# Windowed attention on one core: the v bias as a matmul, and the turned maximum in another bank and place

## The chip, the core and the metric

The kernel runs on one core of a Trainium2 chip. A core has five engines with a queue of their own each: TensorE (PE in the profile, its weight loads PEld), VectorE (DVE), ScalarE (ACT), GpSimd (POOL) and SyncE (SP, which here issues the transfers). They work side by side and hand work over by semaphores. TensorE writes into PSUM, eight banks of 512 fp32 values on each of 128 partitions. The metric is the device time of one execution in microseconds.

## The reference

For x of 4 images with 128 channels and 112 x 112 pixels: a group norm with 32 groups, then a shifted window attention, then the residual.

```python
def reference(x, w_qkv, b_qkv):            # cut
    xs = jnp.roll(_gn(x), (-3, -3), axis=(-2, -1))
    qkv = jnp.einsum('bchw,oc->bohw', xs, w_qkv) + b_qkv[None, :, None, None]
    q, k, v = ...                          # (windows of 7 x 7, 8 heads, 49, 16)
    attn = softmax(einsum('...qd,...kd->...qk', q, k) * hd ** -0.5)
    out = einsum('...qk,...kd->...qd', attn, v)
    return x + jnp.roll(out as image, (3, 3), axis=(-2, -1))
```

Each query's attention weights add up to one. A bias that is added to v therefore arrives in the output as it is.

## The kernel before

**Tiling.** An image is cut into 16 bands of 7 rows, a band into 16 windows of 49 tokens. A *group* is half a band: 8 windows, 392 tokens. There are 4 x 16 x 2 = 128 groups. Heads are kept two by two (32 channels), so there are 4 head pairs. fp32 operands that go through f16 matmuls are split in a high and a low half, and each product is three matmuls.

**Staging.** Every engine runs a function `step(g)`, and the parts in it belong to several groups, as work is pipelined over about five of them. The order of an engine's queue is the order of the code in its `step`; nothing reorders it. A wait holds up all that stands behind it on that engine.

- PE: v projection of g (L708), key sums of g-2 (L766), weighing v by the exponentials of g-2 (L780), q projection of g+1 (L699), row scores of g for the first two head pairs (L723), the turned maximum of g-1 (`turn_max`, L735), the spread of the inverse sums of g-2 (L791), column scores of g-1 (L748, and L755 which subtracts the maximum), row scores of g for the other head pairs (L723), k projection of g+1 (L692).
- ACT: copies k out of PSUM (L354), normalises x of g+2 (L347), high half of the inverse (L382), scales the output's even heads (`evac_even`, L388), copies v (L377), copies q (L359), copies the turned maximum (`evac_neg`, L366), two exponentials of 128x800 (L371).
- DVE: masks q (L558, twice), statistics of the next image where there are any (L485), inverse of the sums and its low half (L570, L575), joins even and odd heads (L582), maximum of the first row scores (L565), low half of q (L550), multiplies by the inverse (L591, writes `mixed`), maximum of the second row scores (L565).
- POOL: adds the v bias to `mixed` (`add_bias`, L291), splits the maximum in two halves (L282, L285), splits k (L273, L275), adds the image and writes the stage (L300), splits x (L263, L265).
- SP: stores a band, loads the same band of the image after next.

**The handovers of interest.** The row scores' maximum goes DVE, POOL (split), PE (L735 turns it from rows into columns), ACT (L366), PE (L755). Row scores of the next group wait for POOL's split of k. The key sums wait for ACT's exponentials. PSUM bank 5 is shared: v is accumulated in it, then the turned maximum is written behind column 392 of it, then the spread inverse over its first 392 columns. So L735 waits for the copy of v, L366 waits for the spread to be done before it reads the bank, L591 and the next v projection wait for L366.

**Around the groups.** Three times, when an image changes, DVE works out the new group norm in small chained operations between its other work (`change_image`). Before the loop a preamble loads the first image, takes its statistics, and makes constants and scaled weights.

Of the kernel before, what the change touches and what calls it, by code (L numbers as in the profile page):

```python
# [17 lines left out]
PC = 2 * HD  # L18
# [17 lines left out]
def window_attention(nc, x, w_qkv, b_qkv, out):  # L36
# [7 lines left out]
    with ctx:  # L44
# [27 lines left out]
        bias = sb("bias", [C, 3])  # L72
        ident = sb("ident", [C, C])
# [39 lines left out]
        bias_added = sem("bias_added")  # L113
# [52 lines left out]
        def _(sp):  # L166
# [12 lines left out]
            load_rows(0, 0, SHIFT, loaded0[PIECES - 1], H - SHIFT)  # L179
            load_rows(1, SHIFT, H - SHIFT, loaded[1], H)  # L180
# [45 lines left out]
        def _(pool):  # L226
# [21 lines left out]
            pool.wait_ge(consts, 15)  # L248
            for a in range(PAIRS):
                for e in range(2):  # L250
                    nc.gpsimd.memset(sum_rows[0:TOK, a, e, :, 2 * a, e], 1.0 / R_SCALE).then_inc(consts, 1)
            for a in range(PAIRS):
                for e in range(2):
                    nc.gpsimd.memset(sum_rows[PITCH:PITCH + TOK, a, e, :, 2 * a + 1, e], 1.0 / R_SCALE).then_inc(consts, 1)
            pool.wait_ge(consts, 31)
# [37 lines left out]
            def add_image(g, t, half):  # L293
                pool.wait_ge(bias_added, g + 1)
# [10 lines left out]
            def step(g, n, par):  # L305
                if live(g - 3):
                    add_bias(g - 3, 1 - par)
# [18 lines left out]
        def _(act):  # L326
# [35 lines left out]
            def evac_neg(g):  # L362
                act.wait_ge(neg_mm, g + 1)
                wait(act, inv_mm, g)
# [25 lines left out]
            def step(g, n, par):  # L390
# [12 lines left out]
                if live(g - 1):  # L403
                    evac_neg(g - 1)
# [21 lines left out]
        def _(dve):  # L426
# [46 lines left out]
            def work_out_scales():  # L473
# [8 lines left out]
                                        ALU.mult).then_inc(scales_ready, 1)  # L482

# [111 lines left out]
            def step(g, n, par, chunks=(), image_at=None, first=None, before=None, after=None):  # L595
# [6 lines left out]
                for chunk in chunks:  # L602
                    take_stats(image_at + chunk * STAT, chunk)
                if live(g - 2):
                    invert(g - 2)
                    low_inverse(g - 2)
                if live(g - 2):
# [66 lines left out]
        def _(pe):  # L674
# [8 lines left out]
            pe.wait_ge(consts, 31)  # L683
# [162 lines left out]
```

## Time and profile before

| | |
|---|---|
| three runs | 947.03, 948.07 and 950.02 us, median 948.07 |
| the profiled execution | 948.07 us, its span 946.0 us |
| instructions | 104,416, of which 46,467 matmuls |
| busy: PE, PEld | 870.3 us (92%), 714.0 us (75%) |
| busy: DVE, ACT, POOL | 758.8 (80%), 666.0 (70%), 741.0 us (78%) |
| TensorE's granted clock | full, but for some stretches at the start, around image changes and at the end |

The span is the time from the first to the last instruction of the program in the profile; what lies around it is about 2 us. The busy time of PE counts a matmul from its start to the modelled end of its passage, and matmuls overlap; what a matmul costs in a stream is the distance between the starts of neighbours. Rows of the timeline are merged where an engine runs the same thing several times ("x64"): then the start is that of the first, and the duration runs to the end of the last.

### The profile page before, as it was taken

The numbers are of one execution on the slowest core, as the hardware profiler recorded it, in microseconds if no ns is written. First come the engines' busy times: TensorE is split into PE (matmuls) and PEld (weight loads), VectorE is DVE, ScalarE is ACT, GpSimd is POOL, SyncE is SP. The second block draws the span as 40 slices with busy tenths as digits, with TensorE's granted clock in tenths as the row PEclk, the third lists the DMA queues.
The fourth block names the chain that finished last, engine by engine and source line by source line (L and its number), as shares of the span: only waits on it lengthen the run. The fifth ranks groups of instructions, "written<-read, shape, count | busy, mean of one in ns | idle before, by whom it ended". The sixth has DMA issues, their size and how long they took to land. (4 is left out here: it accounts for less than half of the span.)

```text
span 946.0 us, 104416 instructions
## 1 busy us (share of the span) xinstructions
PE 870.3 (92%) x46467; PEld 714.0 (75%) x46467; DVE 758.8 (80%) x1399; ACT 666.0 (70%) x1297; POOL 741.0 (78%) x1191
## 2 busy tenths in 40 slices
PE   0579999998999999999999999999899999999974
PEld 0368888887788888887788888888778888888863
DVE  8468888888888888888988888888887878787752
ACT  2357777776777777777677777777667777777742
POOL 1448888887788888888788888888778888888853
PEclk9989999999999999999999999999999999999986
DMA  9402212221211222122121000000000000000001
GB/s 377 176 5 68 63 39 68 68 68 34 68 57 45 68 68 68 34 67 68 34 68 51 34 17 34 34 34 17 34 34 17 34 34 34 17 34 34 34 20 37
DMA packets 29916, 51.96 MB, mean 55 GB/s; under 512 B 3648, under 2 KB 28864, under 8 KB 29760
## 3 DMA queue, kind: packets, MB, share of 16 engines
q1 hardware_dynamic: 29888, 51.59, 15.6%
q8 instruction: 17, 0.28, 0.1%
q14 instruction: 11, 0.09, 0.0%
HBM read 25.89 MB, written 25.69 MB: 55 GB/s over the span
## 5 line engine op out<-in xcount | busy, mean ns | idle before, releaser
L371 ACT ACTIVATE probs_t<-psum,exp_scale 128x800 f32<-128x800 f32 x256 | 223.2, 923 | 133.4 <-PE psum L755 133.4
L565 DVE TENSOR_REDUCE neg_max<-psum 100x16 f32<-100x784 f32 x256 | 249.5, 975 | 56.0 <-PE psum L723 47.0
L291 POOL TENSOR_SCALAR mixed<-mixed,bias 128x392 f32<-128x392 f32 x128 | 161.7, 1264 | 110.2 <-DVE mixed L591 110.2
L723 PEld LDWEIGHTS psum<-k_hi,q_masks 32*128 32x128 f16 x8192 | 177.7, 92 | 56.5 <-issue 52.6
L723 PE MATMUL psum<-k_hi,q_masks 32*128 32x49 f16 x8192 | 200.1, 180 | 13.3 <-issue 10.0
L723 PE MATMUL psum<-k_lo,q_masks 32*128 32x49 f16 x4096 | 184.8, 179 | 0.8 <-issue 0.8
L723 PEld LDWEIGHTS psum<-k_lo,q_masks 32*128 32x128 f16 x4096 | 162.8, 92 | 0.9 <-issue 0.9
L300 POOL TENSOR_TENSOR stage<-mixed,image 128x343 f32 (+7 forms) x256 | 144.1, 582 | 0.4 <-POOL mixed L291 0.4
L347 ACT ACTIVATE xn<-image,shift_c,rstd_c 128x21 f32 (+6 forms) x256 | 132.5, 574 | 8.0 <-DVE shift_c L545 6.2
L748 PE MATMUL psum<-q_masks,k_hi 32*64 32x100 f16 x8192 | 129.8, 221 | 4.1 <-issue 2.6
L780 PE MATMUL psum<-probs_t,v_rows 64*32 64x100 f32 x8192 | 132.2, 254 | 1.1 <-issue 1.1
L766 PE MATMUL psum<-probs_t,sum_rows 128*32 128x49 f32 x8192 | 118.8, 210 | 9.7 <-ACT probs_t L371 2.9
L766 PEld LDWEIGHTS psum<-probs_t,sum_rows 128*32 128x32 f32 x8192 | 104.6, 111 | 28.1 <-issue 24.4
L275 POOL TENSOR_TENSOR k_lo<-k,k_hi 128x392 f16<-128x392 f32 x128 | 116.4, 910 | 10.7
L265 POOL TENSOR_TENSOR xn_lo<-xn,xn_hi 128x392 f16<-128x392 f32 x128 | 116.3, 909 | 10.7
L558 DVE TENSOR_SCALAR q_masks<-q_halves,even_odd 128x800 f16<-128x800 f16 x256 | 119.7, 508 | 0.2
L748 PE MATMUL psum<-q_masks,k_lo 32*64 32x100 f16 x4096 | 112.3, 220 | 2.2 <-issue 2.2
L582 DVE SCALAR_TENSOR_TENSOR summed<-psum,v_scale,even_out 128x392 f32<-128x392 f32 x128 | 80.1, 626 | 40.9 <-ACT even_out L388 40.7
L748 PEld LDWEIGHTS psum<-q_masks,k_hi 32*64 32x64 f16 x8192 | 103.9, 103 | 9.8 <-issue 4.7
L780 PEld LDWEIGHTS psum<-probs_t,v_rows 64*32 64x32 f32 x8192 | 103.3, 106 | 10.2 <-issue 1.4
L708 PE MATMUL psum<-w_hi,xn_hi 128*128 128x128 f16 x512 | 95.0, 223 | 0.0
L708 PE MATMUL psum<-w_hi,xn_lo 128*128 128x128 f16 x512 | 94.9, 223 | 0.0
(112 smaller groups left out, 1824.3 us busy)
## 6 DMA issues: line engine op xcount, KB each, us to landing
out_dram<-stage SPq DMA_DIRECT2D x64, 224.0 KB, 2.1
out_dram<-stage SPq DMA_DIRECT2D x64, 168.0 KB, 1.9
image<-in_x_dram SPq DMA_DIRECT2D x32, 224.0 KB, 2.6
image<-in_x_dram SPq DMA_DIRECT2D x1, 6104.0 KB, 28.5
image<-in_x_dram SPq DMA_DIRECT2D x34, 168.0 KB, 2.6
image<-in_x_dram SPq DMA_DIRECT2D x6, 896.0 KB, 9.5
image<-in_x_dram SPq DMA_DIRECT2D x1, 728.0 KB, 14.6
w_nat<-in_L_conv_w_qkv_dram SPq DMA_DIRECT2D x1, 192.0 KB, 2.6
```

Source lines behind the costliest of these rows:

```text
L275: nc.gpsimd.tensor_tensor(k_lo[:, par, :, 0:TOK], k, k_hi[:, par, :, 0:TOK], ALU.subtract).then_inc(k_split, 1)
L291: nc.gpsimd.tensor_scalar(mixed[:, half, :, :], mixed[:, half, :, :], bias[:, 2:3], None, ALU.add).then_inc(bias_added, 1)
L300: last = nc.gpsimd.tensor_tensor(pixel_view(stage[:, bass.ds(st, BAND)], piece), token_view(mixed[:, half, :, :], piece), pixel_view(image ...
L347: last = nc.scalar.activation(token_view(xn, piece), pixel_view(image[:, bass.ds(at, BAND)], piece), ACT.Identity, bias=shift_c[:, 0:1], s ...
L371: nc.scalar.activation(probs_t[:, 2 * u:2 * u + 2, :, :].rearrange("p h a q -> p h (a q)"), psum[:, COL_BANKS[u], 0:PAIRS * ROWS2], ACT.Ex ...
L558: last = nc.vector.tensor_scalar(both[:, :, e, :], q_halves[:, :, :, :].rearrange("p l w q -> p (l w) q"), even_odd[:, e:e + 1], None, ALU ...
L565: nc.vector.tensor_reduce(neg_max[:, par, 2 * j:2 * j + 2, :], psum[0:ROWS2, ROW_BANKS, 0:GT] .rearrange("p h (w k) -> p h w k", k=TOK), A ...
L708: last = nc.tensor.matmul(psum[:, V_BANK, a * C:(a + 1) * C], xs[:, par, 2 * a:2 * a + 2, :].rearrange("p w k -> p (w k)"), wv[:, 2, :], s ...
L723: last = nc.tensor.matmul(psum[:, ROW_BANKS.start + h - 2 * j, w * TOK:(w + 1) * TOK], q_masks[rows, par, low + w * ROWS2:low + w * ROWS2 ...
L748: nc.tensor.matmul(psum[side, COL_BANKS[h // 2].start + h % 2, a * ROWS2:(a + 1) * ROWS2], k[rows, par, w, :], q_masks[rows, par, low + w ...
L766: last = nc.tensor.matmul(psum[c * PC:(c + 1) * PC, SUM_BANK, SPARE_SUM], sum_rows[:, a, e, :, :, :].rearrange("p t w s -> p (t w s)"), pr ...
L780: last = nc.tensor.matmul(psum[c * PC:(c + 1) * PC, OUT_BANKS.start + s, a * C:a * C + ROWS2], v_rows[side, par, a, c * PC:(c + 1) * PC], ...
```

## The change

1. The v bias. Before, POOL adds it to `mixed` in each group (L291). Now a matmul at the head of each v projection writes it into all 512 columns of the v bank: the stationary operand `ones_rows` has ones in rows 0 and PC (32), the moving operand `bias_rows` the high half of the scaled bias in row 0 and the low half in row PC, read four times over. The twelve v matmuls then accumulate on it. The preamble loads the bias twice (SP), fills the two tiles (POOL) and scales and splits the bias (DVE). POOL's `add_bias` goes, and `add_image` waits for `mixed` itself.
2. The turned maximum goes from bank 5 to bank 0, behind the row scores (columns 400 to 499), and on PE from its place after the first row scores to the one between key sums and weighing. It waits for POOL's split alone; the first row scores wait for ACT's copy of it. ACT makes that copy (L366) two places earlier, before `evac_even`, and no longer waits for the spread. The spread (L791) waits for the copy of v in its place.
3. DVE takes the statistics after the inverse instead of before it.

```diff
-        NEG_BANK, SUM_BANK, QK_BANK, V_BANK, INV_BANK = 5, 3, 4, 5, 5
+        NEG_BANK, SUM_BANK, QK_BANK, V_BANK, INV_BANK = 0, 3, 4, 5, 5
-        SPARE = slice(GT, GT + ROWS2)
+        SPARE = slice(PAIRS * ROWS2, (PAIRS + 1) * ROWS2)
...
+            for row in (0, PC):
+                sp.dma_start(bias_line[row:row + 1, :], b_qkv[2 * C:3 * C].rearrange("(o c) -> o c", o=1)).then_inc(line_loaded, 16)
             load_rows(1, SHIFT, H - SHIFT, loaded[1], H)
...
-            def add_bias(g, half):
+            def add_image(g, t, half):
                 pool.wait_ge(mixed_done, g + 2)
-                pool.sem_inc(waited, 1)
-                nc.gpsimd.tensor_scalar(mixed[:, half, :, :], mixed[:, half, :, :], bias[:, 2:3], None, ALU.add).then_inc(bias_added, 1)
...
             def evac_neg(g):
                 act.wait_ge(neg_mm, g + 1)
-                wait(act, inv_mm, g)
                 wait(act, col_mm, g)
...
                 if live(g - 2):
                     high_inverse(g - 2)
+                if live(g - 1):
+                    evac_neg(g - 1)
                 if live(g - 2):
                     evac_even(g - 2)
...
+                dve.wait_ge(line_loaded, 32)
+                dve.wait_ge(consts, 35)
+                for row in (slice(0, 1), slice(PC, PC + 1)):
+                    chain(nc.vector.tensor_scalar(bias_line[row, :], bias_line[row, :], fit[row, 2:3], X_SCALE, ALU.mult, ALU.mult))
+                    last = nc.vector.tensor_copy(bias_rows[row, :], bias_line[row, :])
+                chain(last)
+                row = slice(PC, PC + 1)
+                nc.vector.tensor_tensor(bias_rows[row, :], bias_line[row, :], bias_rows[row, :], ALU.subtract).then_inc(line_ready, 1)
...
             def scale_rows(g, par):
                 dve.wait_ge(inv_mm, g + 1)
-                dve.wait_ge(neg_ready, min(g + 2, GROUPS) if isinstance(g, int) else g + 2)
...
             def project_v(g, par):
+                if isinstance(g, int) and g == 0:
+                    pe.wait_ge(line_ready, 1)
                 wait(pe, v_evac, g)
                 wait(pe, mixed_done, g - 1)
-                wait(pe, neg_ready, g - 1)
+                nc.tensor.matmul(psum[:, V_BANK, :].rearrange("p (a d) -> p a d", a=PAIRS), ones_rows[:, :, :].rearrange("p s k -> p (s k)"),
+                                 bias_rows[:, None, :].broadcast_to([C, PAIRS, C]), start=True, stop=False, skip_group_check=True)
...
             def row_scores(g, par, j):
...
+                    wait(pe, neg_ready, g)
...
-            def turn_max(g, after_v=True):
-                if after_v:
-                    pe.wait_ge(v_evac, g + 2)
-                else:
-                    pe.wait_ge(mixed_done, g)
+            def turn_max(g):
                 pe.wait_ge(neg_split, g + 1)
-                pe.sem_inc(waited_pe, 1)
...
-            def spread_inverse(g):
+            def spread_inverse(g, after_v=True):
                 pe.wait_ge(inv_split, g + 1)
-                if isinstance(g, int) and g == GROUPS - 1:
-                    pe.wait_ge(neg_ready, g + 1)
+                if after_v:
+                    pe.wait_ge(v_evac, g + 3)
+                else:
                     pe.wait_ge(mixed_done, g + 1)
```

On PE, in the second half of the loop's body, from the last v matmuls to the first q matmul; before (L766 key sums, L780 weighing, L699 q):

```order
L708 MATMUL psum<-w_hi,xn_lo 128x128
L708 MATMUL psum<-w_lo,xn_hi 128x128
L766 MATMUL psum<-probs_t,sum_rows 32x49 x32
L780 MATMUL psum<-probs_t,v_rows 32x100 x32
L696 REGISTER_ALU
L699 MATMUL psum<-xn_hi,w_hi 128x392
```

The same piece of PE now (L775 key sums, L744 the turned maximum, L789 weighing, L709 q):

```order
L721 MATMUL psum<-w_hi,xn_lo 128x128
L721 MATMUL psum<-w_lo,xn_hi 128x128
L775 MATMUL psum<-probs_t,sum_rows 32x49 x32
L744 MATMUL psum<-ident,neg_halves 128x100
L789 MATMUL psum<-probs_t,v_rows 32x100 x32
L709 MATMUL psum<-xn_hi,w_hi 128x392
```

The turned maximum now stands between key sums and weighing. A merged row counts 32 here because each fp32 matmul stands once in the program and twice in the trace.

On POOL, in the second half of the loop's body, before:

```order
L265 TENSOR_TENSOR xn_lo<-xn,xn_hi 128x8x49
L291 TENSOR_SCALAR mixed<-mixed,bias 128x392
L282 TENSOR_SCALAR neg_halves<-neg_max 100x4x8
L285 TENSOR_TENSOR neg_halves<-neg_max,neg_halves 100x4x8
L269 REGISTER_ALU
L273 TENSOR_SCALAR k_hi<-k 128x8x49
```

And now:

```order
L276 TENSOR_TENSOR xn_lo<-xn,xn_hi 128x8x49
L293 TENSOR_SCALAR neg_halves<-neg_max 100x4x8
L296 TENSOR_TENSOR neg_halves<-neg_max,neg_halves 100x4x8
L280 REGISTER_ALU
L284 TENSOR_SCALAR k_hi<-k 128x8x49
```

The bias addition ahead of the split of the maximum is gone; the rest of POOL's queue stands as it did.

## Rows read from the trace of the kernel before

**Rows 1.** The page's first part, busy time and share of the span
```profile
PE 870.3 (92%) x46467; PEld 714.0 (75%) x46467; DVE 758.8 (80%) x1399; ACT 666.0 (70%) x1297; POOL 741.0 (78%) x1191
```

**Rows 2.** Windows view of L699 alone: stretch, length, PE busy (count), PEld, clock, DMA
```profile
258.60:445.90 187.30, 19.13 (x84) 5.86 (x84) 1.00 0.19 60
```

**Rows 3.** Timeline of PE, one regular group: start, duration, line, operation, tiles, count
```profile
405.83 0.34 PE L699 MATMUL psum<-xn_hi,w_hi 128*128 128x392 f16 x1
...
406.18 0.33 PE L699 MATMUL psum<-xn_hi,w_lo 128*128 128x392 f16 x1
406.44 0.20 PE L723 MATMUL psum<-k_hi,q_masks 32*128 32x49 f16 x2
...
407.15 0.22 PE L735 MATMUL psum<-ident,neg_halves 100*128 100x100 bf16 x1
407.20 0.36 PE L791 MATMUL psum<-inv_rows,pick_head 128*128 128x49 f16 x8
...
409.84 0.22 PE L708 MATMUL psum<-w_hi,xn_hi 128*128 128x128 f16 x1
...
410.45 0.22 PE L708 MATMUL psum<-w_lo,xn_hi 128*128 128x128 f16 x1
410.73 0.91 PE L766 MATMUL psum<-probs_t,sum_rows 128*32 128x49 f32 x64
411.57 1.02 PE L780 MATMUL psum<-probs_t,v_rows 64*32 64x100 f32 x64
412.52 0.34 PE L699 MATMUL psum<-xn_hi,w_hi 128*128 128x392 f16 x1
```

**Rows 4.** Timeline of ACT in the same group
```profile
406.42 0.58 ACT L377 COPY v_rows<-psum 128x512 f32<-128x512 f32 x1
...
408.84 1.74 ACT L371 ACTIVATE probs_t<-psum,exp_scale 128x800 f32<-128x800 f32 x2 [0.95 <-PE psum L755]
```

**Rows 5.** Timeline of ACT, then PE, in a group after the second image change
```profile
450.72 1.75 ACT L371 ACTIVATE probs_t<-psum,exp_scale 128x800 f32<-128x800 f32 x2 [1.27 <-PE psum L755]
...
453.31 0.22 PE L708 MATMUL psum<-w_lo,xn_hi 128*128 128x128 f16 x1
453.46 0.91 PE L766 MATMUL psum<-probs_t,sum_rows 128*32 128x49 f32 x64
```

**Rows 6.** Timeline of POOL, then PE, in a group where POOL was early
```profile
477.71 0.91 POOL L275 TENSOR_TENSOR k_lo<-k,k_hi 128x392 f16<-128x392 f32 x1
...
478.87 0.34 PE L699 MATMUL psum<-xn_hi,w_hi 128*128 128x392 f16 x1
...
479.48 0.20 PE L723 MATMUL psum<-k_hi,q_masks 32*128 32x49 f16 x2
```

**Rows 7.** Timeline of DVE, then POOL, in the group of rows 3
```profile
409.43 0.97 DVE L565 TENSOR_REDUCE neg_max<-psum 100x16 f32<-100x784 f32 x1 [0.19 <-PE psum L723]
...
409.45 1.26 POOL L291 TENSOR_SCALAR mixed<-mixed,bias 128x392 f32<-128x392 f32 x1 [0.87 <-DVE mixed L591]
410.68 0.33 POOL L282 TENSOR_SCALAR neg_halves<-neg_max 100x32 bf16<-100x32 f32 x1
411.09 0.29 POOL L285 TENSOR_TENSOR neg_halves<-neg_max,neg_halves 100x32 bf16<-100x32 f32 x1
```

**Rows 8.** Timeline of POOL at the end of the kernel
```profile
939.43 1.26 POOL L291 TENSOR_SCALAR mixed<-mixed,bias 128x392 f32<-128x392 f32 x1 [5.72 <-DVE mixed L591]
940.88 1.26 POOL L300 TENSOR_TENSOR stage<-mixed,image 128x343 f32<-128x343 f32 x3 [0.18 <-POOL mixed L291]
```

**Rows 9.** Timeline of DVE at the end of the preamble
```profile
29.55 0.15 DVE L481 TENSOR_SCALAR exp_scale<-exp_scale 128x1 f32<-128x1 f32 x1
33.28 0.63 DVE L550 SCALAR_TENSOR_TENSOR q_halves<-psum,q_bias,q_halves 128x392 f16<-128x392 f32 x1 [3.58 <-ACT q_halves L359]
```

**Rows 10.** Timeline of POOL, then PE, at the second image change
```profile
446.15 0.24 POOL L285 TENSOR_TENSOR neg_halves<-neg_max,neg_halves 100x32 bf16<-100x32 f32 x1
...
448.00 0.20 PE L723 MATMUL psum<-k_hi,q_masks 32*128 32x49 f16 x2 [1.34 <-issue]
```

More of the change, by code:

```diff
@@ L72, in window_attention @@
         bias = sb("bias", [C, 3])
+        bias_line = sb("bias_line", [PC + 1, C])
+        bias_rows = sb("bias_rows", [C, C], f16)
+        ones_rows = sb("ones_rows", [C, 2, PITCH], f16)
         ident = sb("ident", [C, C])
@@ L112, in window_attention @@
         consts, sized, fitted = sem("consts"), sem("sized"), sem("fitted")
-        bias_added = sem("bias_added")
+        line_loaded, line_ready = sem("line_loaded"), sem("line_ready")
         ident_made, copies_made, picks_found, picks_made = (sem(n) for n in ("ident_made", "copies_made", "picks_found", "picks_made"))
@@ L247, in _ @@
             nc.gpsimd.memset(sum_rows[:, :, :, :, :, :], 0.0).then_inc(consts, 1)
-            pool.wait_ge(consts, 15)
+            nc.gpsimd.memset(bias_rows[:, :], 0.0).then_inc(consts, 1)
+            nc.gpsimd.memset(ones_rows[:, :, :], 0.0).then_inc(consts, 1)
+            pool.wait_ge(consts, 17)
             for a in range(PAIRS):
@@ L251, in _ @@
                     nc.gpsimd.memset(sum_rows[0:TOK, a, e, :, 2 * a, e], 1.0 / R_SCALE).then_inc(consts, 1)
+            nc.gpsimd.memset(ones_rows[0:1, :, 0:TOK], 1.0).then_inc(consts, 1)
+            pool.wait_ge(consts, 26)
+            nc.gpsimd.memset(ones_rows[PC:PC + 1, :, 0:TOK], 1.0).then_inc(consts, 1)
+            pool.wait_ge(consts, 27)
             for a in range(PAIRS):
@@ L254, in _ @@
                     nc.gpsimd.memset(sum_rows[PITCH:PITCH + TOK, a, e, :, 2 * a + 1, e], 1.0 / R_SCALE).then_inc(consts, 1)
-            pool.wait_ge(consts, 31)
+            pool.wait_ge(consts, 35)
             pool.wait_ge(w_scaled, 6)
@@ L305, in step @@
             def step(g, n, par):
-                if live(g - 3):
-                    add_bias(g - 3, 1 - par)
                 if live(g - 1):
@@ L402, in step @@
                     evac_q(g + 1)
-                if live(g - 1):
-                    evac_neg(g - 1)
                 if live(g - 1):
@@ L601, in step @@
                     mask_q(g, par)
-                for chunk in chunks:
-                    take_stats(image_at + chunk * STAT, chunk)
                 if live(g - 2):
@@ L606, in step @@
                     low_inverse(g - 2)
+                for chunk in chunks:
+                    take_stats(image_at + chunk * STAT, chunk)
                 if live(g - 2):
@@ L682, in _ @@
             pe.wait_ge(w_split, 1)
-            pe.wait_ge(consts, 31)
+            pe.wait_ge(consts, 35)
             pe.wait_ge(copies_made, 1)
@@ L709, in project_v @@
                                                 xs[:, par, 2 * a:2 * a + 2, :].rearrange("p w k -> p (w k)"),
-                                                wv[:, 2, :], start=n == 0, stop=n == 2, skip_group_check=True)
+                                                wv[:, 2, :], start=False, stop=n == 2, skip_group_check=True)
                 last.then_inc(v_mm, 1)
@@ L800, in step @@
                     sum_keys(g - 2)
+                if live(g - 1):
+                    turn_max(g - 1)
                 if live(g - 2):
@@ L806, in step @@
                     row_scores(g, par, 0)
-                if live(g - 1):
-                    turn_max(g - 1, live(g))
                 if live(g - 2):
-                    spread_inverse(g - 2)
+                    spread_inverse(g - 2, live(g))
                 if live(g - 1):
```

2 lines of the change are left out of this document (removed).

## The prediction, made before the changed kernel ran

> **What bounds the kernel now.** I began with the busy times [rows 1]: TensorE (PE) is busy for 92% of the span, no other engine for more than 80%. That is a hint only, since five engines hand each other small pieces 128 times over. The period comes next. In the stretch from 258.60 to 445.90 us TensorE runs 84 matmuls of L699, three for a group, so 28 groups take 187.3 us and one takes 6.69 us [rows 2]. Three more such stretches, of 23, 28 and 31 groups, are like it, which makes 110 regular groups of the 128; the other 18 are five at the start, twelve around the three changes of image, and the last.
>
> The reader should then lay one period of PE out by its starts [rows 3]: q projection at 405.83, first row scores 406.44, the turned maximum (L735) 407.15, the spread of the inverse (L791) 407.20, v projection 409.84 to 410.45, the key sums (L766) 410.73, weighing (L780) 411.57, and the next q projection at 412.52. Nowhere does PE stand for long. What must be found is which of the small gaps is a wait, and which only the price of going from one shape of matmul to another.
>
> Two gaps can be told apart by groups in which the suspected partner was early. Between the last v matmul and the first key sum there are 0.28 us in a regular group (410.45 to 410.73), just after the exponentials ended, at 408.84 + 1.74 = 410.58 [rows 3, 4]. At 453.31 the same step takes 0.15 us, with the exponentials done at 452.47, a microsecond earlier [rows 5]. So each regular group has a true wait for ScalarE's (ACT's) exponentials of 0.28 - 0.15 = 0.13 us. The second gap is before the row scores, which wait for GpSimd's (POOL's) split of k. From the first q matmul to the first row score it is 0.61 us in the regular group; it is 0.61 as well from 478.87 to 479.48, where POOL had finished at 477.71 + 0.91 = 478.62, before the q projection even began [rows 3, 6]. So k's split, and with it all of POOL's queue, is not what PE waits for in a regular group. That matters most, because it is the queue that the change makes shorter.
>
> The verdict: PE's own list is 6.69 - 0.13 = 6.56 us per group; the loop exponentials, key sums, weighing, q, row scores, column scores, exponentials is 6.69 and sets the period by a hair.
>
> **What the change removes.** POOL loses L291, 1.26 us per group [rows 7]. By the time that POOL is through with it (409.45 + 1.26 = 410.71), DVE's maximum is finished (409.43 + 0.97 = 410.40), and POOL's split of the maximum starts at 410.68. Without L291 it starts 0.28 us sooner at the very most, and the handover from DVE needs part of that; I take 0.1. So the 1.26 us bring forward what follows by 0.1 us only, and that goes to splits for which PE does not wait. Worth 0 in a regular group. Only the last group gets it in full: there L291 at 939.43 stands alone in front of the last addition at 940.88, and 1.45 us go [rows 8]. The waits on neg_ready and one semaphore increment that disappear cost PE nothing that shows.
>
> **What it adds to PE: the bias matmul.** One matmul of 128x512 per group, at the head of the v projection. The v matmuls of 128 columns start 0.61/11 = 0.0555 us apart (409.84 to 410.45) [rows 3], so 512 columns are 4 x 0.0555 = 0.22 us. From below the bound is the pace of the 392-column ones, two steps from 405.83 to 406.18 in 0.35 us, or 0.175 each: 0.18 is certainly too little. From above 0.175 x 512/392 = 0.23. I take 0.22. It lies on PE's list, and so on the path as soon as the 0.13 us of waiting are filled.
>
> **What it moves on PE: the turned maximum.** L735 leaves its place between the row scores and L791, where the profile gives it 407.20 - 407.15 = 0.05 us, since both neighbours are full-array matmuls or pay their switch anyway. It comes to stand between L766 and L780, both of which write 32 output partitions at a time from fp32 data. The trace never shows that neighbourhood. The nearest row is L708 to L766, full array to those tiles: 0.15 against a pace of 0.055, so the switch costs 0.10. Entry and exit could each cost that, or be hidden in the gap which L766 and L780 have between them already. Bounds: from 0.05 + 0 - 0.05 = 0 to 0.05 + 0.20 - 0.05 = 0.20; below nothing is excluded, since its columns have to be streamed in either place. I take one switch less a little, 0.08.
>
> Sum per group: PE's list becomes 6.56 + 0.22 + 0.08 = 6.86. The loop through the exponentials has L735 in it before and after, but not the v projection: 6.69 + 0.08 = 6.77. PE's own list now sets the period, 0.17 us longer than before.
>
> **New waits and reordered queues, costed at nothing.** Each has a cover. (1) The weighing, q and row scores are now queued on PE behind L735, which waits for POOL's split of the maximum. POOL ends it at 411.09 + 0.29 - 0.10 = 411.28; PE gets there at about 411.57 + 0.09 [rows 3, 7]. Cover 0.35 us; every 0.1 beyond costs 12 us over the kernel. (2) L791 now waits for the copy of v out of PSUM. The copy ends at 406.42 + 0.58 = 407.00, which is 2.12 us after the start of that period's L780 (411.57 - 6.69 = 404.88), and PE came to this place 2.27 us after it [rows 3, 4]. Cover 0.15 less the handover: thin. (3) ACT's copy of the turned maximum goes ahead of even_out. It needs 0.24 us and L735 comes earlier than even_out's releaser by the whole of L780, 0.95 us. (4) DVE's statistics go behind the inverse; they fill a time in which DVE would wait for even_out. (5) In the preamble SP issues two more transfers ahead of image 1, POOL four memsets and DVE six small operations. DVE stands idle for 3.58 us in front of its first L550 at 33.28, and its last small operation there takes 0.15 us, so six with their handovers some 1.2 us [rows 9]. Hidden.
>
> **The irregular groups.** At an image change PE stands for 1.34 us before the row scores (until 448.00), since DVE was late with the maximum and POOL's splits ended late [rows 10]. The bias matmul would vanish in such a gap. But L735 now stops PE before the weighing until the split of the maximum, ending at 446.15 + 0.24 = 446.39; from there L735, L780 and q take about 0.2 + 0.95 + 0.6 us, which puts the row scores at 448.15 instead of 448.00. That is the regular group's loss again, so the twelve count alike. For the start and the last group, where PE is partly at its slower pace and partly waiting, +1 us.
>
> **Sum.** 122 groups x 0.17 = 20.7; start +1; last addition -1.45: +20 us. The profiled execution is itself the median, 948.07 us, with a span of 946.0. So 968 us.
>
> **The rivals.**
> A new wait (slower, 15%): cover (1) or (2) is not there, for instance because L791 finds v's copy 0.1 to 0.2 us late. Then each period is 6.96 to 7.06: 980 to 992 us. For it speaks how thin cover (2) is; against it that PE's own list delays L791 too.
> POOL's queue is the bound after all (faster, 5%): k's split sets the period, PE has hidden room, and the split comes 0.1 us sooner. 122 x 0.10 + 1.45 = 14 us less, 934. This decides if PE's list before were below 6.3 us, so that both additions fit. For it speaks that POOL is busy 78% [rows 1] and next in line; against it the equal 0.61 us at 479.
> The additions disappear in gaps (no change, 8%): L735 free, and more waiting in the list than the 0.13 us found. Within 3 us of 948. The page on kernel optimization of the Trainium skill ("Trainium Kernel Development and Optimization", Performance Expectations) says that busy time of pipelined matmuls is a bad measure of room and that of weight loads a good one; here the loads are busy for 75% [rows 1], which would leave room for one more matmul. The starts in rows 3 leave next to none.
> A wide matmul is cheaper than its columns (slower by less, 6%): at 0.13 us instead of 0.22 the list is 6.77, +0.08 per group, 957 us. The Trainium skill has such a figure ("TensorE: Matmul & The Clock Gate", Back-to-back issue gap): about 131 ns for 512 columns in a stream with weight loads, and 81 ns for 128 columns. Rows 3 speak against it on both sides, 392 columns at 175 ns and 128 at 55.
>
> **How the numbers follow.** My forecast has 66%, with its own range from the bounds: list +0.20 - 0.13 + 0 = +0.07 gives 956, +0.23 + 0.20 - 0.13 = +0.30 gives 984. The range of 956 to 984 leaves out the faster rival, most of no change and the top of the new wait. What a measurement of this kernel can tell from no change is about 0.3%, 3 us. Faster 5%; same 7%; slower 88%.
>
> **What would show it.** Regular periods of 6.86 us from q projection to q projection; 0.15 us instead of 0.28 between last v matmul and first key sum; 0.22 us between the bias matmul and the first v matmul; L766's last to L780's first longer by 0.13 us with L735 in it; POOL with some 160 us less of busy time and 1.3 us more of idleness in each period. If L791 starts well over 0.11 us after the last row score, or L735 starts right after POOL's split, a new wait has come. A period under 6.75 would mean that I have misread which gaps are waits.

## The result, and the profile after

The changed kernel takes 965.38 us (median of 963.44 to 965.49), the kernel before 948.64 us beside it (947.03 to 950.02). The ratio is 1.0173, with a 95% interval of 1.0156 to 1.019: slower by 1.7%. The profiled span grew by 16.0 us, from 946.0 to 962.0 (in executions of 948.07 and 963.83 us).

In the kernel after, line numbers are shifted: L717 is the bias matmul, L721 the v projection, L775 the key sums, L744 the turned maximum, L789 the weighing, L709 the q projection, L737 row scores, L801 the spread.

The page of the kernel after, its first two parts; they answer to [rows 1]:

```profile
PE 897.0 (93%) x46595; PEld 723.9 (75%) x46595; DVE 737.9 (77%) x1404; ACT 655.8 (68%) x1297; POOL 596.9 (62%) x1067
...
PEclk9979999999999999999999999999999999999996
```

POOL lost 144 us of busy time (L291's 1.26 us, 128 times, is 161; some of its other work became longer), and DVE 21 us. TensorE gained 27 us, and the kernel is longer by 16. One regular period answers to [rows 2] and [rows 3]. The windows view of L709 alone (stretch, length, PE busy and count, PEld, clock, DMA):

```profile
257.05:449.88 192.83, 19.16 (x84) 5.88 (x84) 1.00 0.18 58
```

192.83 us for 28 groups is 6.887 us for one, instead of 6.69. The timeline of PE inside one such group (start, duration, engine, line, operation, shapes, count):

```profile
412.58 0.38 PE L717 MATMUL psum<-bias_rows,ones_rows 128*128 128x512 f16 x1
412.79 0.22 PE L721 MATMUL psum<-w_hi,xn_hi 128*128 128x128 f16 x1
...
413.40 0.22 PE L721 MATMUL psum<-w_lo,xn_hi 128*128 128x128 f16 x1
413.55 0.91 PE L775 MATMUL psum<-probs_t,sum_rows 128*32 128x49 f32 x64
414.39 0.22 PE L744 MATMUL psum<-ident,neg_halves 100*128 100x100 bf16 x1
414.54 1.02 PE L789 MATMUL psum<-probs_t,v_rows 64*32 64x100 f32 x64
415.49 0.34 PE L709 MATMUL psum<-xn_hi,w_hi 128*128 128x392 f16 x1
```

The reader is to see three distances. From the bias matmul to the first v matmul there are 0.21 us (0.215 as median over the groups, from the trace's nanoseconds, as for all three-digit figures here). From the last v matmul to the key sums it is 0.15, which was 0.28: the wait for ACT's exponentials is gone. From the key sums over the turned maximum to the weighing it is 0.99, which was 0.84. What ACT and POOL do around it:

```profile
411.57 1.74 ACT L374 ACTIVATE probs_t<-psum,exp_scale 128x800 f32<-128x800 f32 x2 [1.31 <-PE psum L764]
```

```profile
413.32 0.56 POOL L293 TENSOR_SCALAR neg_halves<-neg_max 100x32 bf16<-100x32 f32 x1 [1.78 <-DVE neg_max L576]
413.97 0.24 POOL L296 TENSOR_TENSOR neg_halves<-neg_max,neg_halves 100x32 bf16<-100x32 f32 x1
```

The exponentials end at 413.31, 0.24 us before the key sums. POOL ends its split at 414.21 and PE gets to L744 at 414.39, so it doesn't wait there.

**Where the 16.0 us are.** I measured from start to start of the q projections. The 110 regular groups take 0.194 us more each as a median and 0.196 as a mean, +21.6. The twelve groups around the three image changes take *less*. The windows view over the four groups of each change, before and then after:

```profile
226.50:258.58 32.08, 2.74 (x12) 0.84 (x12) 0.95 0.16 50
445.94:478.84 32.90, 2.74 (x12) 0.84 (x12) 0.90 0.15 49
666.22:698.46 32.24, 2.73 (x12) 0.84 (x12) 0.95 0.07 25
```

```profile
226.28:257.05 30.77, 2.74 (x12) 0.84 (x12) 1.00 0.15 52
449.88:480.31 30.43, 2.74 (x12) 0.84 (x12) 1.00 0.16 53
673.14:703.95 30.81, 2.74 (x12) 0.84 (x12) 1.00 0.07 26
```

97.2 us became 92.0: -5.2. The first q projection comes 0.86 us later (32.34 instead of 31.48), the first five groups together take 1.2 us more, and the stretch from the last q projection to the end is 2.5 us shorter (37.6 instead of 40.1). 21.6 - 5.2 + 0.9 + 1.2 - 2.5 = 16.0.

So three things had to be explained: the 0.194, the gain at the image changes, and whether the additions to PE are the whole story or POOL's relief is worth something.

### The profile page after: what moved, and what is told of

The parts are those of the page before. It is cut to its first block, busy times and chain, and to the rows that moved or that the text cites. A ratio compares the mean times of both kernels' runs of the same rounds, so it can differ in the third digit from the quotient of the medians.

```text
span 962.0 us, 104413 instructions
## 1 busy us (share of the span) xinstructions
PE 897.0 (93%) x46595; PEld 723.9 (75%) x46595; DVE 737.9 (77%) x1404; ACT 655.8 (68%) x1297; POOL 596.9 (62%) x1067
## 4 chain that ended last, share of the span: by engine, by line
PE 87%; DVE 7%; issue 3%; POOL 1%; DMA 1%; ACT 1%; SPq 0%; POOLq 0%; DVEq 0%; ACTq 0%
PE psum L737 17%; PE psum L789 12%; PE psum L757 11%; PE psum L775 10%; PE psum L721 8%; PE psum L709 8%; PE psum L702 8%; PE psum L801 4%; PE psum L764 4%; PE psum L717 3%; PE psum L744 2%; DVE neg_max L576 2%; DVE stats L496 2%; DVE q_halves L561 1%; DMA image<-in_x_dram 1%
## 5 line engine op out<-in xcount | busy, mean ns | idle before, releaser
L293 POOL TENSOR_SCALAR neg_halves<-neg_max 100x32 bf16<-100x32 f32 x128 | 60.4, 472 | 290.3 <-DVE neg_max L576 290.3
L737 PEld LDWEIGHTS psum<-k_hi,q_masks 32*128 32x128 f16 x8192 | 175.6, 91 | 47.6 <-issue 46.4
L737 PE MATMUL psum<-k_hi,q_masks 32*128 32x49 f16 x8192 | 198.4, 179 | 4.5 <-issue 2.5
L737 PE MATMUL psum<-k_lo,q_masks 32*128 32x49 f16 x4096 | 182.9, 179 | 0.0
L737 PEld LDWEIGHTS psum<-k_lo,q_masks 32*128 32x128 f16 x4096 | 161.2, 91 | 0.0
L789 PE MATMUL psum<-probs_t,v_rows 64*32 64x100 f32 x8192 | 131.8, 253 | 1.2 <-issue 1.2
L581 DVE RECIPROCAL inv<-psum 128x49 f32<-128x49 f32 x128 | 60.1, 470 | 92.2 <-PE psum L775 92.2
L775 PE MATMUL psum<-probs_t,sum_rows 128*32 128x49 f32 x8192 | 117.8, 209 | 2.9 <-ACT probs_t L374 2.9
L775 PEld LDWEIGHTS psum<-probs_t,sum_rows 128*32 128x32 f32 x8192 | 100.3, 111 | 16.4 <-ACT probs_t L374 3.1
L789 PEld LDWEIGHTS psum<-probs_t,v_rows 64*32 64x32 f32 x8192 | 103.0, 106 | 8.5 <-issue 1.4
L569 DVE TENSOR_SCALAR q_masks<-q_halves,even_odd 128x800 f16<-128x800 f16 x256 | 98.1, 426 | 0.2
L721 PE MATMUL psum<-w_lo,xn_hi 128*128 128x128 f16 x512 | 94.2, 222 | 0.6 <-issue 0.6
```

Of the source, the lines that this page charges most:

```text
L569: last = nc.vector.tensor_scalar(both[:, :, e, :], q_halves[:, :, :, :].rearrange("p l w q -> p (l w) q"), even_odd[:, e:e + 1], None, ALU ...
L721: last = nc.tensor.matmul(psum[:, V_BANK, a * C:(a + 1) * C], xs[:, par, 2 * a:2 * a + 2, :].rearrange("p w k -> p (w k)"), wv[:, 2, :], s ...
L737: last = nc.tensor.matmul(psum[:, ROW_BANKS.start + h - 2 * j, w * TOK:(w + 1) * TOK], q_masks[rows, par, low + w * ROWS2:low + w * ROWS2 ...
L775: last = nc.tensor.matmul(psum[c * PC:(c + 1) * PC, SUM_BANK, SPARE_SUM], sum_rows[:, a, e, :, :, :].rearrange("p t w s -> p (t w s)"), pr ...
L789: last = nc.tensor.matmul(psum[c * PC:(c + 1) * PC, OUT_BANKS.start + s, a * C:a * C + ROWS2], v_rows[side, par, a, c * PC:(c + 1) * PC], ...
```

## The experiments

All ratios are to the kernel before, run on the same chip beside them. There were three chips, on which the kernel before took 949.32 us (experiments 1 to 4), 949.51 (5 and 7 to 9) and 948.36 (6 and 10 to 12). The periods and the windows are of one profiled execution each.

**1. The bias alone.** The v bias as a matmul and POOL's L291 gone; the turned maximum stays where it was, and so do the statistics.

```diff
-                    add_bias(g - 3, 1 - par)
...
+                nc.tensor.matmul(psum[:, V_BANK, :].rearrange("p (a d) -> p a d", a=PAIRS), ones_rows[:, :, :].rearrange("p s k -> p (s k)"),
+                                 bias_rows[:, None, :].broadcast_to([C, PAIRS, C]), start=True, stop=False, skip_group_check=True)
```

> The bias matmul and all that belongs to it, with the turned maximum in its old place and bank and DVE's old order. Theory (PE's own list against the loop through the exponentials): the list was 6.56 us and gets 0.215 for the matmul, 6.78, the loop stays at 6.69; so regular periods of 6.78, 110 x 0.09 = +10 us. At the three image changes no gain, if the 5 us which the changed kernel saved there come from the new place of the turned maximum: 959 us. Rival (those 5 us come from POOL, which is free of the bias addition): 954 us. Rival (the matmul hides in gaps): periods of 6.69, 949 us.

Measured: 952.82 us, ratio 1.0033 (1.0013 to 1.0053). The period is 6.780 us, +0.087, and the last v matmul to the key sums 0.149. A matmul of 0.215 us costs 0.087, because 0.13 of it goes into the wait for ACT. The four groups at an image change take 30.4 us (31.3 at the second): the rival's guess that the gain there comes with POOL's relief holds, not the theory's. The second change holds a stretch at the lower clock and takes 0.9 us longer for it.

**2. The turned maximum alone.** Bank 0 and the place ahead of the weighing; POOL keeps the bias.

```diff
-        NEG_BANK, SUM_BANK, QK_BANK, V_BANK, INV_BANK = 5, 3, 4, 5, 5
+        NEG_BANK, SUM_BANK, QK_BANK, V_BANK, INV_BANK = 0, 3, 4, 5, 5
...
                 if live(g - 2):
                     sum_keys(g - 2)
+                if live(g - 1):
+                    turn_max(g - 1)
                 if live(g - 2):
                     weigh(g - 2, par)
```

> The turned maximum in its new place and bank, with its waits and ScalarE's new order; the bias addition stays on POOL. Theory: two switches more on PE, +0.10 us in the list (6.66) and in the loop through the exponentials (6.79); the loop sets the period, 6.79, with 0.28 us between last v matmul and first key sum as before the change. 110 x 0.10 = +11, image changes -5: 954 to 955 us. Rival (the new place costs only when PE's list is the bound): 6.69, 944 us. Rival (POOL sets the pace where it still has the bias): the wait of the turned maximum for POOL's split shows in each period, over 6.85, 965 us or more.

Measured: 960.82 us, ratio 1.0109 (1.0092 to 1.0126). The period is 6.793 us, as expected, but the total is 6 us above: the regular groups make 110 x 0.10 = 11.0 of the span's +12.0, the first five groups 3.1 (44.2 instead of 41.1) and the image changes -2.1. The key sums still come 0.278 us after the last v matmul. So the move lengthens the loop through the exponentials itself, and the wait for them stays whole. With POOL's addition still there, the image changes take 95.1 us, all at full clock.

**3. The change without its matmul.** It leaves the v bias out of the computation.

```diff
-                nc.tensor.matmul(psum[:, V_BANK, :].rearrange("p (a d) -> p a d", a=PAIRS), ones_rows[:, :, :].rearrange("p s k -> p (s k)"),
-                                 bias_rows[:, None, :].broadcast_to([C, PAIRS, C]), start=True, stop=False, skip_group_check=True)
```

> The changed kernel without the bias matmul; the v bias is left out of the result. Theory: list 6.67, loop 6.79, so 6.79 a period and the wait for the exponentials is back, 0.27 to 0.28 us between v and key sums: 965.4 - 110 x 0.10 = 954 us. Rival (a new wait, not PE's list, gives the changed kernel its 6.89): stays at 963 to 965. Rival (the matmul costs its full 0.215 a group): 6.67 a period, 941 us.

Measured: 956.08 us, ratio 1.0059 (1.0042 to 1.0076); period 6.793, the same as in 2, with POOL's L291 gone. In a regular group POOL's relief is worth nothing to the third digit; against 2 the whole gain of 4.7 us lies in the rest. The image changes, again at full clock, take 92.0 us instead of 2's 95.1. (This kernel also has part 3 of the change, which 2 has not.)

**4. Two bias matmuls.** The second writes the same values over the first.

```diff
                 nc.tensor.matmul(psum[:, V_BANK, :].rearrange("p (a d) -> p a d", a=PAIRS), ones_rows[:, :, :].rearrange("p s k -> p (s k)"),
                                  bias_rows[:, None, :].broadcast_to([C, PAIRS, C]), start=True, stop=False, skip_group_check=True)
+                nc.tensor.matmul(psum[:, V_BANK, :].rearrange("p (a d) -> p a d", a=PAIRS), ones_rows[:, :, :].rearrange("p s k -> p (s k)"),
+                                 bias_rows[:, None, :].broadcast_to([C, PAIRS, C]), start=True, stop=False, skip_group_check=True)
```

> The changed kernel with the bias matmul issued twice in a row, the second over the first, so that the result is the same. Theory (PE's list sets the period, with no slack left in it): the full 0.215 us more in each of the 110 regular groups, 7.10 a period, and in most of the others: 965.4 + 25 = 989 to 991 us. Rival (there is slack left in the period): under +15, so below 980.

Measured: 1004.23 us, ratio 1.0561 (1.0543 to 1.0578). The period is 7.100, 0.213 more, as expected; the total is not, since every second group needs 7.60 while DVE takes statistics. The timeline of DVE, of POOL and of PE in such a group:

```profile
324.73 0.93 DVE L586 SCALAR_TENSOR_TENSOR inv_rows<-inv_hi,low_rows,inv 128x49 f16<-128x49 f16 x1 [0.46 <-ACT inv_hi L385]
325.58 0.61 DVE L496 BATCH_NORM_STATS2 stats<-image  x1
326.12 0.60 DVE L593 SCALAR_TENSOR_TENSOR summed<-psum,v_scale,even_out 128x392 f32<-128x392 f32 x1
...
332.15 0.27 DVE L586 SCALAR_TENSOR_TENSOR inv_rows<-inv_hi,low_rows,inv 128x49 f16<-128x49 f16 x1 [0.30 <-ACT inv_hi L385]
```

```profile
324.71 1.26 POOL L306 TENSOR_TENSOR stage<-mixed,image 128x343 f32 x3
```

```profile
326.86 0.25 PE L759 MATMUL psum<-q_masks,k_hi 32*64 32x100 f16 x8 [0.42 <-DVE summed L593]
```

POOL's image addition started 0.02 us before DVE's L586, which then took 0.93 us instead of 0.27. Behind it stand the statistics, where part 3 of the change put them, and behind those the join for which PE waits.

**5. The same with the statistics ahead of the inverse again.**

```diff
+                for chunk in chunks:
+                    take_stats(image_at + chunk * STAT, chunk)
                 if live(g - 2):
                     invert(g - 2)
                     low_inverse(g - 2)
-                for chunk in chunks:
-                    take_stats(image_at + chunk * STAT, chunk)
```

> two_matmuls with DVE's statistics ahead of the inverse again, as in the kernel before. two_matmuls had 7.10 us in its regular groups and 7.60 in every second one as long as there were statistics to take: DVE's low half of the inverse stood 0.93 us behind a POOL addition, then the statistics, then the join, and the column scores waited. Theory (the new order of the statistics removed the cover): the 7.60 are gone, 7.10 throughout, 1004 - 31 x 0.5 = 989 us. Rival (the collision with POOL alone does it, whatever the order): stays above 1000.

Measured: 990.0 us, ratio 1.0428 (1.041 to 1.0445). All regular groups take 7.10 us; the 7.60 are gone. 14 us for the place of one instruction.

**6. The change with only that part undone** (the edit of 5 on the changed kernel).

> The changed kernel with its third part undone: DVE takes the statistics ahead of the inverse again. Theory (at a period of 6.89 us the statistics are covered in either place; it was only at 7.10 us that their place cost 0.5 us in every second group): period 6.887 unchanged, 965.4 +- 1.5. Rival (the new place still gives or costs something): 0.05 us per group while statistics are taken, 90 groups, so 961 or 970.

Measured: 965.54 us, ratio 1.0187 (1.016 to 1.0214), period 6.887. At this period the statistics are covered in either place.

**7. POOL without the bias addition, nothing else.** It leaves the v bias out of the computation.

```diff
-                if live(g - 3):
-                    add_bias(g - 3, 1 - par)
```

> The kernel before without the bias addition on POOL (L291) and nothing in its place; the v bias is left out of the result. Theory: POOL's queue does not set the regular period, which stays at 6.69; what goes is the 1.45 us at the end, and some 5 us at the three image changes, where L291 slows DVE's small operations down (0.48 and 0.41 us instead of 0.2 while it runs). 942 to 943 us. Rival (POOL's queue is the bound): regular periods of 6.6 or less, 934 us or less. Rival (the 5 us at the image changes have another cause): 947 us.

Measured: 942.34 us, ratio 0.9925 (0.9908 to 0.9941); the period is 6.693 as before. POOL's queue does not bound the regular groups. Of the 7.0 us that the span lost, 6.0 are the twelve groups at the image changes (91.2 us instead of 97.2).

**8. The exponentials' signal earlier.** Only the order of the sixteen matmuls that subtract the maximum, with a semaphore after the first half, so that the first exponential may start earlier.

```diff
-                for a in range(PAIRS):
-                    for h in range(HP):
+                for u, a, h in ((u, a, h) for u in range(2) for a in range(PAIRS) for h in (2 * u, 2 * u + 1)):
...
+                        if (u, a, h) == (0, PAIRS - 1, 1):
+                            last.then_inc(col_half, 1)
```

> The kernel before, with the 16 matmuls of L755 in another order: the first two head pairs first, with a semaphore of their own on which the first exponential waits. Theory (the loop through the exponentials sets the period, PE's list is 6.56): the first exponential starts up to 0.09 us sooner, the period is 6.60, 110 x 0.09 = -10 us: 938 to 939 us. The gap between last v matmul and first key sum shrinks from 0.28 to 0.19. Rival (PE's list is all that counts and the 0.13 us are no wait): 6.69 and 948. Rival (16 matmuls of two row groups at a time run slower than those of four): 0.1 us more in the list and the loop, 955 us or more.

Measured: 946.99 us, ratio 0.9968 (0.9955 to 0.9981); period 6.673 instead of the 6.60 expected. The wait shrank from 0.13 to 0.09 us and the sixteen matmuls in the new order cost 0.02 more (0.214 instead of 0.194). This run has another use. It has POOL's bias addition, but no stretch at the lower clock at its image changes. Windows over the four groups of the first two, of this kernel, and then of the one without POOL's bias (experiment 7):

```profile
228.40:259.94 31.54, 2.73 (x12) 0.84 (x12) 1.00 0.16 51
446.80:478.36 31.56, 2.73 (x12) 0.84 (x12) 1.00 0.16 51
```

```profile
227.38:257.77 30.39, 2.73 (x12) 0.84 (x12) 1.00 0.16 53
445.08:475.46 30.38, 2.73 (x12) 0.84 (x12) 1.00 0.16 53
```

At full clock the addition costs 1.2 us per image change. The rest of what the kernel before lost there (32.1, 32.9, 32.2 against 31.6) goes with its stretches at the 1.2 GHz level (a mean of 0.95 and 0.90 of the full clock in its windows above). It had four of them there, and 2.5 us are 0.6 for each. In experiments 1, 10 and 12 the one image change with such a stretch took 0.9, 0.5 and 1.2 us longer than the other two of the same execution. Why 1.2: the timeline of DVE, then of POOL, in the kernel before,

```profile
239.84 0.51 DVE L531 SCALAR_TENSOR_TENSOR rs<-rs_t,rs 128x8 f32<-128x8 f32 x1
...
241.86 0.17 DVE L531 SCALAR_TENSOR_TENSOR rs<-rs_t,rs 128x8 f32<-128x8 f32 x1
```

```profile
239.75 1.26 POOL L291 TENSOR_SCALAR mixed<-mixed,bias 128x392 f32<-128x392 f32 x1 [0.82 <-DVE mixed L591]
```

and of DVE and POOL in experiment 8, then of DVE in experiment 7:

```profile
233.62 0.48 DVE L517 TENSOR_TENSOR work_a<-work_b,var_row 128x32 f32<-128x32 f32 x1
234.13 0.19 DVE L518 TENSOR_REDUCE g_var<-work_a 128x8 f32<-128x32 f32 x1
234.35 0.40 DVE L519 TENSOR_SCALAR g_var<-g_var 128x8 f32<-128x8 f32 x1
...
241.43 0.51 DVE L531 SCALAR_TENSOR_TENSOR rs<-rs_t,rs 128x8 f32<-128x8 f32 x1
```

```profile
243.13 0.22 POOL L282 TENSOR_SCALAR neg_halves<-neg_max 100x32 bf16<-100x32 f32 x1 [0.53 <-DVE neg_max L565]
```

```profile
239.90 0.17 DVE L523 SCALAR_TENSOR_TENSOR rs<-rs_t,rs 128x8 f32<-128x8 f32 x1
```

The group norm's small chained operations ran beside POOL's L291, since both start when DVE has finished `mixed`, and single ones then took 0.4 to 0.5 us instead of 0.17 to 0.19. They stand ahead of the maximum for which POOL and PE wait. Four of them are slowed at each change: L517 by 0.29 us, L519 by 0.23 and L531 twice by 0.34 (at 241.43 and once more in the next group). That is 1.20 us, the whole of the difference. POOL's own queue is not it: at the change its split of the maximum (L282) stood idle for DVE's maximum after L291 was through.

**9. POOL's bias addition behind the split of k** (with 8's edit), so that it would fill POOL's idle time.

```diff
-                if live(g - 3):
-                    add_bias(g - 3, 1 - par)
                 if live(g - 1):
                     split_max(g - 1, 1 - par)
                 if live(g):
                     split_k(g, par)
+                if live(g - 3):
+                    add_bias(g - 3, 1 - par)
```

> early_exp, and POOL's bias addition stands behind its split of k instead of ahead of its split of the maximum. Theory: at the image changes it no longer runs beside DVE's small operations and no longer ahead of the splits, so that most of 5 us go beside the 10 of early_exp: 934 us. Rival (the addition does as much harm where it stands now, beside DVE's work on the way to the join): no better than early_exp alone, 938 us or more.

Measured: 996.94 us, ratio 1.051 (1.0485 to 1.0536), periods of 6.67 and 7.53 in turn. The theory failed by 63 us. Timeline of POOL, then of DVE, then of PE:

```profile
301.43 2.10 POOL L265 TENSOR_TENSOR xn_lo<-xn,xn_hi 128x392 f16<-128x392 f32 x1
303.49 0.22 POOL L282 TENSOR_SCALAR neg_halves<-neg_max 100x32 bf16<-100x32 f32 x1
```

```profile
302.00 0.76 DVE L558 TENSOR_SCALAR q_masks<-q_halves,even_odd 128x800 f16<-128x800 f16 x2
```

```profile
305.63 0.20 PE L723 MATMUL psum<-k_hi,q_masks 32*128 32x49 f16 x2 [0.78 <-issue]
```

With the addition in front of it, POOL's split of x came to run beside DVE's masks and statistics. L265 took 2.10 us instead of 0.91 (60 of its 128 runs took 1.9 or more), and the split of k came late for the row scores.

**10. The bias on ACT.** ACT stood idle for 0.95 us ahead of the exponentials [rows 4]. It adds the bias there, and POOL adds the image one group later at the same place of its queue.

```diff
-                nc.gpsimd.tensor_scalar(mixed[:, half, :, :], mixed[:, half, :, :], bias[:, 2:3], None, ALU.add).then_inc(bias_added, 1)
+                nc.scalar.activation(mixed[:, half, :, :], mixed[:, half, :, :], ACT.Identity, bias=bias[:, 2:3]).then_inc(bias_added, 1)
...
-                if live(g - 3):
-                    add_image(g - 3, n - 2 + par, 1 - par)
+                if live(g - 4):
+                    add_image(g - 4, n - 2, par)
```

> The kernel before with the v bias added on ScalarE (ACT) instead of GpSimd (POOL): ACT adds it to mixed of group g-3 between the copy of the turned maximum and the exponentials, where it stood idle for 0.95 us per group in the run without POOL's bias; POOL adds the image one group later, at the same place of its queue. What the addition takes: about as ACT's other 128x392 instructions, 0.59 us, so 0.36 us of the idle time are left. Theory (the room beside TensorE is free, the gain lies at the image changes where POOL got in DVE's way): period 6.693 us as before, about 30.4 us for four groups at an image change, 942.3 as without the bias plus 1.0 at the end, so 943 (941.5 to 945). Rival (ACT is nearly as tight as TensorE, since exponentials now start behind one more instruction that waits for DVE's mixed): exponentials late by 0.1 us in each group, 955.

Measured: 942.6 us, ratio 0.9944 (0.9924 to 0.9964), period 6.691. Timeline of ACT:

```profile
407.02 0.62 ACT L363 ACTIVATE mixed<-mixed,bias 128x392 f32<-128x392 f32 x1
408.07 1.75 ACT L368 ACTIVATE probs_t<-psum,exp_scale 128x800 f32<-128x800 f32 x2 [0.43 <-PE psum L754]
```

The addition takes 0.62 us and 0.43 of the idle time are left. This kernel is faster than the kernel before and than the changed one, and leaves nothing out.

**11. The same, with POOL's image addition in its old group but behind the split of x**, where POOL had 2 us of idle time.

```diff
                 if live(g + 2):
                     split_x(g + 2, par)
+                if live(g - 3):
+                    add_image(g - 3, n - 2 + par, 1 - par)
```

> The same addition on ACT, but POOL adds the image in the same group as before and behind the split of x, where POOL stood idle for 2.03 us (DVE's maximum comes at 2.0 us after the split of x). The image addition then runs beside DVE's multiplication by the inverse and the second maximum instead of beside the join. Theory of the idle room: 943 again, period 6.693. Rival (POOL's 0.98 us and DVE's operations hold each other up there, as when the bias addition was moved behind k's split): POOL or DVE durations of 1.5 us and more, maximum late, periods of 7 us in some groups, 950 to 990.

Measured: 966.23 us, ratio 1.0189 (1.0161 to 1.0218), periods of 6.69 and 7.05 in turn: the rival. Timeline of POOL, then of DVE:

```profile
378.87 0.99 POOL L295 TENSOR_TENSOR stage<-mixed,image 128x392 f32 x1 [1.21 <-ACT mixed L363]
...
385.48 2.42 POOL L295 TENSOR_TENSOR stage<-mixed,image 128x343 f32 x3 [1.18 <-ACT mixed L363]
387.86 0.22 POOL L282 TENSOR_SCALAR neg_halves<-neg_max 100x32 bf16<-100x32 f32 x1
```

```profile
386.84 0.76 DVE L557 TENSOR_SCALAR q_masks<-q_halves,even_odd 128x800 f16<-128x800 f16 x2
```

In every second group the addition comes in three pieces. They took 2.42 us here instead of 1.28 in their usual place: the middle one alone 1.38 instead of 0.24, ending 0.10 us after DVE's masks. POOL's split of the maximum started that much later.

**12. The edits of 8 and 10 together.**

> The bias on ACT with the column scores of the first two head pairs finished and signalled first, as in the run that did only this (0.02 us per group less, 946.99). Theory (the two gains add up): period 6.67, 943 - 2 = 941. Rival (ACT can no longer use the earlier signal, as its queue now has the bias addition in front of the exponentials): period 6.69 or more, 943 to 945.

Measured: 940.8 us, ratio 0.9931 (0.9905 to 0.9957), period 6.673: in the period the two gains add up. In the total that is not shown. It is the fastest here by median, but its interval overlaps that of 10.

## Why the prediction came out as it did

**What bounds the kernel: held.** PE's own list was 0.13 us shorter than the loop through the exponentials. Experiment 1 shows both numbers (0.215 us added, 0.087 paid), and experiment 2 shows that the loop is what the move lengthens: 6.693 + 0.10 = 6.793, with the wait intact.

**Bias matmul 0.22: held** (0.215, and 0.213 for a second one). The page "TensorE: Matmul & The Clock Gate" of the Trainium skill (Back-to-back issue gap) gives about 131 ns for 512 columns as the sustained distance, and about 216 ns from its formula for an isolated matmul. The traces here agree with the second: 0.215 us in the midst of a stream.

**The turned maximum 0.08: right mechanism, size a little low.** Key sums to it took 0.138 us and from it to the weighing 0.148, in place of one switch of 0.135: +0.151. Less the 0.055 in its old place that is 0.096. Two whole switches were paid where I took one less a little. The block behind it, from L791 to the column scores, also grew, from 0.295 to 0.303 us. Together with the bias matmul's 0.215, less 0.127 of wait, that is 0.19. The period's forecast of +0.17 became +0.194, 2.9 us over the 110 groups (21.6 against 18.7).

**POOL's addition worth nothing in a regular group: held.** Experiments 2 and 3 have the same period with and without it, and so have 7 and the kernel before. The rival "POOL's queue is the bound" falls.

**The new waits.** Cover (1), reckoned at 0.35 us, was 0.18 (414.21 to 414.39): POOL's L293 took 0.56 us beside DVE's masks, not 0.33. It was enough. Cover (2), the thin one, was there: the spread starts 0.111 us after the last row score, as L735 did before. Cover (4), the statistics behind the inverse, was called safe because they would fill a wait. True at 6.89 us (experiment 6); at 7.10 us the same order cost 14 us (experiments 4 and 5). Cover (5), the preamble "hidden", missed: the first q projection comes 0.86 us later. The small operations themselves (five, not the six that I counted) are through at 32.83 and hidden. But POOL's split of the weights now starts a microsecond later, and meets one of DVE's group norm operations, which takes 0.73 us more. Timeline of DVE, then of POOL, after, and the same operation before:

```profile
25.07 0.92 DVE L527 TENSOR_TENSOR work_b<-work_a 128x32 f32<-128x32 f32 x1
```

```profile
25.04 0.90 POOL L268 TENSOR_TENSOR w_lo<-w_t,w_hi 128x384 f16<-128x384 f32 x1 [11.59 <-issue]
```

```profile
24.93 0.19 DVE L516 TENSOR_TENSOR work_b<-work_a 128x32 f32<-128x32 f32 x1
```

**"The twelve count alike": this step failed.** I charged 12 x 0.17 = +2.0 us; measured are -5.2. I followed the wait at the image change only back to "DVE was late with the maximum", and did not ask why DVE was late. Its chain of small operations stood beside L291, the very instruction that the change removes, and I priced L291 only by POOL's own queue [rows 7]. What the runs show in its place: the addition beside that chain cost 1.2 us per change, 3.5 in all (experiment 7 against 8, at full clock; experiments 2 and 3 give 3.1). Against it stand 0.85 us in all for what PE has more to do (92.0 against experiment 7's 91.2), where 2.0 were forecast. The new stop came, as forecast:

```profile
233.49 0.22 PE L744 MATMUL psum<-ident,neg_halves 100*128 100x100 bf16 x1 [1.32 <-POOL neg_halves L296]
...
240.93 0.22 PE L744 MATMUL psum<-ident,neg_halves 100*128 100x100 bf16 x1 [0.48 <-POOL neg_halves L296]
```

The remaining part, some 2.5 us over the three changes, goes with the stretches at the lower clock which the profile before had there and the one after had not (97.2 us in the kernel before against 94.7 in experiment 8, with the same queue on POOL). Experiments 1, 10 and 12 had one such stretch at one of the changes each, without POOL's bias, so I can't call their absence an effect of the change.

**The ends.** I had +1 for start and last group and -1.45 for the last addition; measured are +0.9 + 1.2 and -2.5. That the sums agree is chance. The first five groups take 40.3 to 44.5 us among the kernels of the experiments, in no order that I can name, and stretches at the lower clock lie in them and in the tail; what each kernel gains or loses there stays open.

Of the span, 20.3 us were forecast and 16.0 came: 2.9 more in the regular groups, 7.2 less at the image changes, nothing at the ends. The two errors partly cancel, and 2.5 of the 7.2 go with the clock. That the total comes out 4.3 us from the forecast, and not 7.2, is luck.

## What to carry to other kernels

An instruction that is off the critical path can still be on it through its neighbour: before pricing a removed or moved GpSimd instruction by its own queue, look at what VectorE runs in the same microsecond, and above all at chains of small operations. If a third engine has an idle gap ahead of an instruction that always waits (here ScalarE's 0.95 us before the exponentials), try the work there and keep the pair's other instructions in their order: experiments 9 and 11 moved one on GpSimd into its idle time and lost 50 us against 8 and 24 us against 10. And a matmul between two others of a different tile shape costs two switches, 0.10 us here on top of its columns.

## What I had not expected of the hardware

VectorE and GpSimd hold each other up, and which of the two pays differs from case to case. A 0.19 us operation took 0.92, ending at 25.99, just after POOL's two-input L268 (25.04 + 0.90 = 25.94); DVE's L586 took 0.93 instead of 0.27 and ended 0.07 us after the first piece of POOL's addition (0.88 us long from 324.71). The other way round, POOL's L265 took 2.10 instead of 0.91 beside DVE's masks and statistics. The page "SBUF — State Buffer" of the Trainium skill (SBUF: two separate sides) describes a pair of ports shared by the two as an exclusive lock, held for the whole instruction by the one that starts first. The first two cases agree. The third does not: L265 started at 301.43, before DVE's masks at 302.00, and the masks took no longer than elsewhere (0.76 us for the two). POOL's one-input L291 does not either: it ran from 239.75 to 241.01, and the DVE operation that started at 239.84 was through at 240.35, delayed by 0.34 us, and the next ones ran freely.
